# Order of the steps between a linear and a causal attention: fourth powers, causal roots and the first transposes moved

## The chip, the cores and the metric

One Trainium2 chip, all 8 cores, each with its own 16 of the 128 images and no exchange between them. The time is the device time of the slowest core in microseconds (us), median of the runs.

## The reference, cut to what matters

```
h = tokenize(x)                       # 4x4 patches -> 256 tokens of 64 channels for each image
# linear attention of layernorm(h): b = images
qkv = x @ W_qkv + b_qkv;  q, k, v = split(qkv)
q -= mean(q);  k -= mean(k);  q2 = q*q;  k2 = k*k
k2 = l2norm(k2 / (sum(k2) + 1e-7), over the tokens)      # needs sums of fourth powers
q2 = l2norm(q2 / (sum(q2) + 1e-7), over the channels)    # the same
attn = v + q2 @ (k2^T @ v) / sqrt(N);  h += attn @ W_out + b_out
# causal attention and routed experts of layernorm(h)
u = layernorm(h);  n = rmsnorm(u) * ln1_w
q, k, v = n @ wq, n @ wk, n @ wv; rotary positions; causal softmax(q k^T / 4) v
x = u + y @ wo;  out = x + sum over the top 2 of 8 experts of gate * (silu(f@w1)*(f@w3))@w2
h += out
```

## The kernel before

Each core keeps its tokens in SBUF as four groups (t = 0 to 3) of four images, 128 x 512 float32 each. Three stages follow each other and overlap at their borders: tokenizing (a), linear attention (b), causal attention (c), then the experts (d). Every engine has one program for each stage, a Python generator that yields between parts; a string for each engine (`FIRST_TURNS`, L2531 to L2534) says in which order the parts of b and c are issued, one letter for each part. An engine works strictly in the order in which its instructions are issued, and waits on semaphores. So the order in the stage's own list (between its yields) and the string together are the schedule, written by hand.

What one group t passes in the linear attention, by the functions that the steps below name:

- TensorE `transpose_in` brings the tokens into bank 0, ScalarE `transposed` copies them (`ht_ready`) and their squares (`hsq_ready`); VectorE `statistics`, ScalarE `root_scale` (`b_sd`, L1022) and VectorE `inverse_roots` (`b_rstd`) make the scale of the layer norm.
- TensorE `project` writes q, k, v, o; the evictions apply the scale: VectorE `scale_projections` (L1248, counted by `qkv_ready`) one half, ScalarE `scale_second` (L1007, `second_scaled`) the other half, to which GpSimd `add_bias` (L928) adds the bias.
- ScalarE `squares`, VectorE `square_sums` (sums L1213 and L1214, reciprocal `b_f` L1220), GpSimd `scale` (L913, L914): the scaled squares `b_q2n` and `b_k2n`. ScalarE `fourths` squares them again (L1014, L1016).
- TensorE `products` transposes the query squares, multiplies keys with values (L1126) and sums the keys' fourth powers (L1131). ScalarE `products_out` evicts (`b_qt` L991, `b_kvd` L996, two instructions). VectorE `key_norms` (L1225), `query_norms` (sum L1230, lower bound `b_nqm` L1233), ScalarE `root_norms`, TensorE `fold_output` (L1139), VectorE `fold_norms` (reciprocals, then `b_mx` L1265), TensorE `outputs` (L1146), VectorE `finish` (L1272), GpSimd `add_tokens` (L921) and `add_values` (L933), which gives the group's tokens `h2` (`h2_ready`).

The causal attention works ahead for a group in the same way: ScalarE `squares` (L1535), VectorE `statistics` and `variances`, GpSimd `centre` (L1466, tokens less their mean), ScalarE `roots` (`c_rs` L1545, `c_sdm` L1548), GpSimd `normalise` (L1471), VectorE `rms_factor` (reciprocal `c_rr`, L1893), GpSimd `rms_normalise` (L1477), TensorE `use_ut` (L1719, transposes), VectorE `copy_urt` (L1964). Then TensorE projects queries, keys and key sines (L1756) and values (L1746); VectorE rotates them (L1935, L1958); the scores of 12 slots for each group follow, each with a maximum on VectorE (`c_mx`, L1901) and an exponential on ScalarE (L1563).

SP issues the loads of the constants and, once `qc_ready` is 2, the four loads of the query heads `c_qh`. Banks: bank 0 is the linear attention's transpose bank and the causal attention's first score bank `pS[0]`; banks 6 and 7 (`pA`, `pB`) and 1 and 5 are the projections of the linear attention before they are causal banks. So the first causal use of a bank waits for the last linear read of it.

The lines that set the order around the change, in the kernel before:

```
# ScalarE, linear attention        # VectorE, linear attention
squares(2, 2)                      inverse_roots(3)
root_scale(3)                      yield
yield                              square_sums(2)
scale_second(3, (0, 1))            key_norms(1)
fourths(1, 1)                      query_norms(1, 1)
yield                              yield
products_out(1)                    fold_norms(1)
root_norms(1, 1)                   scale_projections(3, (0, 1))
```

Of the kernel before, what the change touches and what calls it, by code (L numbers as in the profile page):

```python
# [44 lines left out]
GROUPS = PAIRS // 2  # L45
# [791 lines left out]
def linear_attention_phase(nc, functions, sem, banks, tile, weights, tokens, h1, h2):  # L837
# [66 lines left out]
    def gpsimd(pool):  # L904
# [5 lines left out]
        def scale(t, u):  # L910
            pool.wait_ge(S["f_ready"], t + 1)
            wait(pool, "qt_mm", t - 1)
            nc.gpsimd.tensor_tensor(tiles(Q2N[u % 2][:]), tiles(Q2[:]), each(F[:, 0:8]), ALU.mult).then_inc(S["scaled_ready"], 1)  # L913
            nc.gpsimd.tensor_tensor(tiles(K2N[u % 2][:]), tiles(K2[:]), each(F[:, 8:16]), ALU.mult).then_inc(S["scaled_ready"], 1)  # L914
# [8 lines left out]
        def add_bias(t, halves):  # L923
            for j in halves:
                pool.wait_ge(S["second_scaled"], 4 * t + (2 * j + 2))
                second = QKV[t % 3][:, 2 * j:2 * j + 2, :, 64:128]
                b = bias[:].rearrange("p (b c) -> p b c", b=4).unsqueeze(1).broadcast_to([128, 2, 4, 64])
                nc.gpsimd.tensor_tensor(second, second, b, ALU.add).then_inc(S["second_ready"], 1)  # L928
# [22 lines left out]
        yield  # L951
        scale(1, 1)
        yield
        scale(2, 2)
        yield
        add_bias(3, (0, 1))
        add_tokens(2, 2)
        yield
        add_values(1, 1)
# [10 lines left out]
    def scalar(act):  # L970
# [94 lines left out]
        squares(2, 2)  # L1065
        root_scale(3)
        yield
        scale_second(3, (0, 1))
        fourths(1, 1)
        yield  # L1070
        products_out(1)
        root_norms(1, 1)
# [14 lines left out]
    def tensor(pe):  # L1087
# [86 lines left out]
        project(3, 1)  # L1174
        yield
        products(1, 1)
        yield
        fold_output(1)
        outputs(1)
        yield  # L1180
        products(2, 2)
# [10 lines left out]
    def vector(dve):  # L1192
# [109 lines left out]
        yield  # L1302
        inverse_roots(3)
        yield
        square_sums(2)
        key_norms(1)
        query_norms(1, 1)
        yield
        fold_norms(1)
        scale_projections(3, (0, 1))  # L1310
        finish(1)
        yield
        query_norms(2, 0)
# [19 lines left out]
def causal_attention_phase(nc, functions, ctx, sem, banks, wpack, cpack, H2, before, flat_loaded):  # L1333
# [307 lines left out]
    def tensor(pe):  # L1641
# [75 lines left out]
        def transpose_four(dst, src, done):  # L1717
            for q in range(4):
                last = nc.tensor.transpose(dst[:, 128 * q:128 * q + 128], src[:, 128 * q:128 * q + 128], c("ident", 128))  # L1719
            last.then_inc(S[done], 1)  # L1720
# [7 lines left out]
        def use_ut(t, u):  # L1728
            pe.wait_ge(S["ur_ready"], t + 1)
            if t == 0:  # L1730
                pe.wait_ge(before["qkv_ready"], 4 * GROUPS)
                pe.wait_ge(before["second_scaled"], 4 * GROUPS)
            wait(pe, "ks_ready", 2 * t)
            wait(pe, "kc_ready", 2 * t)
            transpose_four(pB, UR[u % 2], "ut_mm")

        def use_v(t):
            if t == 0:
# [20 lines left out]
        def first_queries():  # L1759
            pe.wait_ge(S["prep_act"], 4)  # L1760
            pe.wait_ge(S["urt_ready"], 1)
            project_both(0, (pB, pA), "q_mm")

        def first_keys():
            pe.wait_ge(before["ht_ready"], GROUPS)
            pe.wait_ge(before["hsq_ready"], GROUPS)
            project_both(1, first_cos, "k_mm")

        def first_key_sines():
# [89 lines left out]
    def vector(dve):  # L1859
# [100 lines left out]
        def copy_urt(t):  # L1960
            dve.wait_ge(S["ut_mm"], t + 1)
            wait(dve, "k_mm", 4 * t)
            wait(dve, "v_mm", t)
            nc.vector.tensor_copy(URT[:], pB[:]).then_inc(S["urt_ready"], 1)  # L1964

        def router_logits(t):

# [558 lines left out]
def first_schedule(engine):  # L2526
# [1 line left out]
    return ["a"] * (1 + CHUNKS * PAIRS + 3) + list(LAST_CHUNKS[engine].replace(" ", ""))  # L2528


FIRST_TURNS = {"gpsimd": "bbbb cccccccccccccc b bb cccccc b c b cccc b ccccc b ccccccc",  # L2531
               "scalar": "bbbbb cccccc bb cccc b cccc bb ccc b cc b cccccc b cccccccccccc",
               "tensor": "bbbbbb cccccccccccccccc cc b c b cccccc b cc b cccccccccc",
               "vector": "bbb ccccccc b c b ccc b ccccc b cc b c b c b ccccc b c b c b cccccccccc"}  # L2534


def second_schedule(engine):
# [134 lines left out]
```

## Time and profile before

| | us |
|---|---|
| median of 3 runs (lowest, highest) | 539.82 (539.59, 540.14) |
| the profiled execution's own time | 538.87 |
| its span on the slowest core, core 0 | 536.5 |
| TensorE matmul busy in it | 465.3 (87%) |
| VectorE, ScalarE, GpSimd busy | 370.2, 298.6, 286.0 |

The rows below come from this one execution. A row of the timeline gives the start, the time, the engine, the line, the operation, what it writes and reads, and in brackets the idle time of the engine just ahead with what ended it; x4 means that four instructions of a kind are told in one row. Instructions of one engine overlap a little, so a start can lie before the end of the one ahead. PE is TensorE, DVE VectorE, ACT ScalarE, POOL GpSimd. PEclk is the granted clock of TensorE: 1.00 is 2.4 GHz, 0.50 is 1.2 GHz.

### The profile page before, as it was taken

Reading aid. Unit: us, or ns where it says so; the run is one execution under the profiler, and the core shown is the slowest. Engines: PE = TensorE matmul, PEld = TensorE weight load, DVE = VectorE, ACT = ScalarE, POOL = GpSimd, SP = SyncE. Lnnn points to the kernel's source line nnn. Section 1 sums busy time; section 2 is a strip of 40 time slices with the busy share of each in tenths; the row PEclk is TensorE's granted clock in tenths of the full one; section 3 lists DMA queues with packets and bytes.
Section 4 is the critical chain, followed back from the end, with each engine's and each line's share of the span. In section 5 each row is a group of like instructions: output and inputs, shape, how many; then the busy total and the mean of one; then the engine's idle time right before and its main releaser. Section 6 shows DMA issues by size and latency. Waiting matters only on the chain. (4 is left out here: it accounts for less than half of the span.)

```text
span 536.5 us, 11558 instructions; the slowest of 8 cores (529.1 to 536.5 us)
## 1 busy us (share of the span) xinstructions
PE 465.3 (87%) x4197; PEld 283.1 (53%) x4204; DVE 370.2 (69%) x712; ACT 298.6 (56%) x706; POOL 286.0 (53%) x264
## 2 busy tenths in 40 slices
PE   1799999999998977488998999998678799999997
PEld 1354555555553436357877788787423244444443
DVE  2635889988989894869795876976475654544453
ACT  3476676766844653635785596686552533444442
POOL 0058797788522433565454463756391744466650
PEclk9999999999999995759998999999888999999999
DMA  8980041240000006401120030159004255656600
GB/s 231 341 305 2 2 159 60 100 159 1 2 2 2 1 1 165 157 1 40 43 79 2 12 70 2 41 125 179 4 0 90 42 113 130 140 116 147 131 20 21
DMA packets 18951, 43.41 MB, mean 81 GB/s; under 512 B 6992, under 2 KB 7248, under 8 KB 17872
## 3 DMA queue, kind: packets, MB, share of 16 engines
q1 hardware_dynamic: 18896, 42.68, 30.4%
q8 instruction: 34, 0.56, 0.4%
q14 instruction: 21, 0.17, 0.1%
HBM read 37.30 MB, written 1.18 MB: 72 GB/s over the span
## 5 line engine op out<-in xcount | busy, mean ns | idle before, releaser
L2312 PE MATMUL bank<-h,d_wsb 64*128 64x512 f32 x176 | 89.4, 635 | 10.3 <-DVE d_hidden L2370 7.5
L2267 ACT ACTIVATE d_silu<-bank 128x512 f32<-128x512 f32 x88 | 52.3, 597 | 78.4 <-PE bank L2313 73.8
L1450 POOL TENSOR_TENSOR c_pr<-c_pr,c_rsum 128x512 f32<-128x512 f32 x48 | 50.3, 1049 | 55.5 <-DVE c_rsum L1908 55.2
L1563 ACT ACTIVATE c_pr<-bank,c_mx 128x128 f32<-128x128 f32 (+1 forms) x128 | 52.4, 429 | 34.8 <-DVE c_mx L1901 34.6
L2313 PE MATMUL bank<-d_gate_slots,d_wsb 64*128 64x512 f32 x128 | 66.1, 636 | 0.0
L2370 DVE TENSOR_TENSOR d_more_hidden<-d_silu,bank 128x512 f32<-128x512 f32 x56 | 38.4, 685 | 37.5 <-ACT d_silu L2267 37.3
L678 DVE TENSOR_TENSOR a_prod<-bank,a_q 128x512 f32<-128x512 f32 x64 | 43.9, 686 | 24.9 <-PE bank L589 24.2
L2312 PEld LDWEIGHTS bank<-h,d_wsb 64*128 64x128 f32 x176 | 30.1, 191 | 44.9 <-issue 17.8
L437 ACT ACTIVATE a_wbc<-bank 128x512 f32<-128x512 f32 x64 | 34.6, 594 | 33.5 <-PE bank L611 33.3
L2236 POOL TENSOR_TENSOR d_more_hidden<-d_more_hidden,d_gate_slots 128x512 f32<-128x512 f32 x18 | 22.7, 1272 | 46.6 <-DVE d_more_hidden L2370 46.5
L2245 POOL TENSOR_TENSOR d_gate_slots<-h,d_gate_slots 128x512 f32<-128x512 f32 x32 | 41.3, 1301 | 7.6 <-DMA d_gate_slots<-gate_lines 7.6
L686 DVE TENSOR_TENSOR a_vw<-bank,a_wbc 128x512 f32<-128x512 f32 x64 | 43.3, 676 | 1.9 <-issue 0.5
L1901 DVE TENSOR_REDUCE c_mx<-bank 128x2 f32<-128x512 f32 (+1 forms) x48 | 32.5, 681 | 17.0 <-PE bank L1677 13.6
L694 DVE TENSOR_REDUCE a_ag<-a_vw 128x32 f32<-128x512 f32 x64 | 43.1, 675 | 0.0
L2370 DVE TENSOR_TENSOR d_hidden<-d_silu,bank 128x512 f32<-128x512 f32 x32 | 21.9, 686 | 28.8 <-ACT d_silu L2267 28.8
L611 PE MATMUL bank<-a_wt,a_csb 64*64 64x512 f32 x256 | 40.6, 598 | 0.0
L1691 PE MATMUL bank<-c_csb,c_pr 128*128 128x128 f32 x192 | 30.2, 281 | 11.4 <-ACT c_pts L1571 4.6
L1677 PEld LDWEIGHTS bank<-c_kr,c_qh 128*128 128x128 f32 x256 | 31.1, 192 | 6.1 <-issue 6.0
L589 PE MATMUL bank<-a_x,a_w_key 64*64 64x256 f32 x256 | 32.1, 379 | 2.4 <-DVE a_vw L686 2.3
L593 PE MATMUL bank<-a_x,a_w_value 64*64 64x256 f32 x256 | 32.4, 382 | 1.9 <-DVE a_vw L686 1.9
L1677 PE MATMUL bank<-c_kr,c_qh 128*128 128x128 f32 x256 | 33.8, 275 | 0.0
L593 PE MATMUL bank<-a_early,a_w_value 64*64 64x256 f32 x256 | 32.6, 382 | 0.0
(241 smaller groups left out, 1141.1 us busy)
## 6 DMA issues: line engine op xcount, KB each, us to landing
a_x<-in_x SPq DMA_DIRECT2D x4, 2048.0 KB, 12.9
d_gate_slots<-gate_lines SPq DMA_DIRECT2D x16, 512.0 KB, 8.3
a_early<-in_x SPq DMA_DIRECT2D x3, 2048.0 KB, 27.2
d_gate_slots<-gate_lines SPq DMA_DIRECT2D x16, 252.0 KB
a_early<-in_x SPq DMA_DIRECT2D x4, 512.0 KB, 9.4
c_qh<-in_cc SPq DMA_DIRECT2D x4, 512.0 KB, 10.5
c_qh<-c_qc SPq DMA_DIRECT2D x16, 128.0 KB, 2.3
h<-c_ft SPq DMA_DIRECT2D x16, 128.0 KB, 2.4
```

The costliest lines, as they stand in the source:

```text
L593: last_v = nc.tensor.matmul(pV[j % 2][out_rows, o], w_value[rows, out_rows], patch_row(X[tv % BUFFERS][rows], 2 * g + r), start=True, stop ...
L678: nc.vector.tensor_tensor(by_patch(products_of(CHUNKS * t + p)), by_patch(pK[p % 2][:]), over_pixels(Q[t % 2][:, 32 * p:32 * p + 32]), ALU ...
L686: nc.vector.tensor_tensor(VW[j % 2][:], pV[j % 2][:], WBC[j % 4][:], ALU.mult).then_inc(S["vw_ready"], 1)
L694: nc.vector.tensor_reduce(AG[t % 2][:, 32 * g:32 * g + 32], by_patch(VW[j % 2][:]), AX.X, ALU.add).then_inc(S["ag_ready"], 1)
L1450: nc.gpsimd.tensor_tensor(p, p, each(RSUM[n % 4][:, 0:segments], 512 // segments), ALU.mult).then_inc(S["probs_ready"], 1)
L1563: last = nc.scalar.activation(PR[n % 4][:, o], pS[n % 3][:, o], ACT.Exp, bias=MX[n % 3][:, b:b + 1], accum_out=SUM[n % 4][:, b:b + 1])
L1677: last = nc.tensor.matmul(pS[n % 3][:, m:m + 128], q[:, i, o + 128:o + 256], k[i][:, o + 128 * kb:o + 128 * kb + 128], start=False, stop=( ...
L2245: nc.gpsimd.tensor_tensor(gates, F2[u][:], gates, ALU.mult).then_inc(S["xg_ready"], 1)
L2267: nc.scalar.activation(SG[k][:], pH1[own(t, n)][:], ACT.Silu).then_inc(S["silu_ready"], 1)
L2312: nc.tensor.matmul(pH1[own(t, n)][:], wsb[gate_rows, cols], F2[u][gate_rows, :], start=True, stop=True)
L2313: last = nc.tensor.matmul(third(t, n)[:], wsb[up_rows, cols], gated[up_rows, :], start=True, stop=True)
L2370: nc.vector.tensor_tensor(HG[(UNITS * t + n) % RING][:], SG[g % 2][:], third(t, n)[:], ALU.mult).then_inc(S["hh_ready"], 1)
```

## The change

It moves steps and adds or removes no computation.

- ScalarE: the fourth powers of group 1 stand ahead of the scaled evictions of group 3.
- VectorE: the causal attention's slots 7 to 9, with the reciprocal `c_rr` in the last, stand ahead of the part that begins with the key norms of group 1; in that part the evictions of group 3 go ahead of the folding of the norms; the squared sums of group 2 move behind the copy of the first transposed causal tokens; the query norms of group 2 move behind the rotation of the first queries.
- GpSimd: the bias of group 3 is added ahead of the scaling of group 2.
- TensorE: the folding of group 1 joins the part of its products; its outputs come behind the first causal transposes. These go to bank 0 (`pS[0]`) instead of `pB` and wait for the last reads of that bank; the waits for the last evictions go to the first queries. The key sines stand ahead of the products of group 2, and the values ahead of the folding of group 2 instead of behind its outputs.

```diff
 # gpsimd, linear attention
         scale(1, 1)
         yield
+        add_bias(3, (0, 1))
+        yield
         scale(2, 2)
-        yield
-        add_bias(3, (0, 1))
         add_tokens(2, 2)
 # scalar, linear attention
         root_scale(3)
         yield
+        fourths(1, 1)
         scale_second(3, (0, 1))
-        fourths(1, 1)
 # tensor, linear attention
         products(1, 1)
-        yield
         fold_output(1)
+        yield
         outputs(1)
 # vector, linear attention
         inverse_roots(3)
         yield
-        square_sums(2)
         key_norms(1)
         query_norms(1, 1)
-        yield
+        scale_projections(3, (0, 1))
         fold_norms(1)
-        scale_projections(3, (0, 1))
+        yield
+        square_sums(2)
         finish(1)
 # causal attention
             if t == 0:
-                pe.wait_ge(before["qkv_ready"], 4 * GROUPS)
-                pe.wait_ge(before["second_scaled"], 4 * GROUPS)
+                pe.wait_ge(before["ht_ready"], GROUPS)
+                pe.wait_ge(before["hsq_ready"], GROUPS)
...
-            transpose_four(pB, UR[u % 2], "ut_mm")
+            transpose_four(pS[0] if t == 0 else pB, UR[u % 2], "ut_mm")
...
             pe.wait_ge(S["urt_ready"], 1)
+            pe.wait_ge(before["qkv_ready"], 4 * GROUPS)
+            pe.wait_ge(before["second_scaled"], 4 * GROUPS)
             project_both(0, (pB, pA), "q_mm")
 
         def first_keys():
-            pe.wait_ge(before["ht_ready"], GROUPS)
-            pe.wait_ge(before["hsq_ready"], GROUPS)
             project_both(1, first_cos, "k_mm")
...
-            nc.vector.tensor_copy(URT[:], pB[:]).then_inc(S["urt_ready"], 1)
+            nc.vector.tensor_copy(URT[:], (pS[0] if t == 0 else pB)[:]).then_inc(S["urt_ready"], 1)
...
-FIRST_TURNS = {"gpsimd": "bbbb cccccccccccccc b bb cccccc b c b cccc b ccccc b ccccccc",
+FIRST_TURNS = {"gpsimd": "bbbb cccccccccccccc bb b cccccc b c b cccc b ccccc b ccccccc",
                "scalar": "bbbbb cccccc bb cccc b cccc bb ccc b cc b cccccc b cccccccccccc",
-               "tensor": "bbbbbb cccccccccccccccc cc b c b cccccc b cc b cccccccccc",
-               "vector": "bbb ccccccc b c b ccc b ccccc b cc b c b c b ccccc b c b c b cccccccccc"}
+               "tensor": "bbbbb cccccccccccccccc b ccc b c b ccccc b cc b cccccccccc",
+               "vector": "bbb ccccccc b cccc b ccccc b cc bb c b c b ccccc b c b c b cccccccccc"}
```

## Rows read from the trace of the kernel before

**Rows 1.** Span and mean granted clock of cores, three of eight.

```profile
core 0: 536.5 us, clock 0.952
core 1: 529.1 us, clock 0.964
...
core 7: 535.3 us, clock 0.948
```

**Rows 2.** A window, core 0: PE, PEld, DVE, ACT, POOL busy; PEclk, DMA share, GB/s.

```profile
236.00:242.00 6.00, 5.12 (x16) 2.29 (x15) 4.24 (x8) 2.90 (x5) 4.86 (x4) 0.50 0.01 3
```

**Rows 3.** Timeline, core 0, 224 to 229 us: ScalarE's last evictions, and behind them.

```profile
224.81 1.57 ACT L1007 ACTIVATE b_qkv<-bank,b_rstd 128x256 f32<-128x256 f32 x4 [0.58 <-DVE b_rstd L1238]
...
226.25 0.65 ACT L1014 ACTIVATE b_q2s<-b_q2n 128x512 f32<-128x512 f32 x1
...
226.77 0.64 ACT L1016 ACTIVATE b_k2s<-b_k2n 128x512 f32<-128x512 f32 x1
...
227.39 0.31 ACT L1548 ACTIVATE c_sdm<-c_mu,c_eps_rms 128x8 f32<-128x8 f32 x1
227.47 2.08 PE L1126 MATMUL bank<-b_k2n,b_qkv 128*128 128x128 f32 x8 [3.52 <-ACT b_k2s L1016]
...
227.66 1.04 POOL L1471 TENSOR_TENSOR c_u<-c_u,c_rs 128x512 f32<-128x512 f32 x1 [1.79 <-ACT c_rs L1545]
```

**Rows 4.** Timeline, core 0, 231 to 236 us: norms of group 1, causal reciprocal.

```profile
231.08 0.57 ACT L996 ACTIVATE b_kvd<-bank 64x128 f32<-64x128 f32 x2 [2.89 <-PE bank L1131]
...
232.47 0.17 DVE L1233 TENSOR_SCALAR b_nqm<-b_nq 128x8 f32<-128x8 f32 x1
232.56 0.19 DVE L1893 RECIPROCAL c_rr<-c_sdm 128x8 f32<-128x8 f32 x1
...
232.89 1.04 POOL L1477 TENSOR_TENSOR c_ur<-c_u,c_rr 128x512 f32<-128x512 f32 x1 [4.20 <-DVE c_rr L1893]
...
233.27 0.61 DVE L1265 TENSOR_TENSOR b_mx<-bank,b_rk 64x128 f32<-64x128 f32 x2
...
233.91 1.66 DVE L1248 SCALAR_TENSOR_TENSOR b_qkv<-bank,b_rstd,bw_bias 128x256 f32<-128x256 f32 x4
```

**Rows 5.** Timeline, core 0, 233 to 243 us: to the reciprocal for group 3.

```profile
233.94 2.08 PE L1146 MATMUL bank<-b_mx,b_qt 128*128 128x128 f32 x8 [0.86 <-DVE b_mx L1265]
...
235.89 2.49 POOL L928 TENSOR_TENSOR b_qkv<-b_qkv,bw_bias 128x512 f32<-128x512 f32 x2
...
236.95 0.69 DVE L1964 COPY c_urt<-bank 128x512 f32<-128x512 f32 x1 [0.21 <-PE bank L1719]
...
237.79 2.93 PE L1756 MATMUL bank<-c_urt,c_w_in 64*128 64x512 f32 x6 [0.88 <-DVE c_urt L1964]
238.27 0.17 DVE L1233 TENSOR_SCALAR b_nqm<-b_nq 128x8 f32<-128x8 f32 x1
...
239.59 1.28 POOL L933 TENSOR_TENSOR h<-b_o,b_voh 128x512 f32<-128x512 f32 x1
...
239.90 1.29 DVE L1935 TENSOR_TENSOR c_qc<-bank,c_csb 128x512 f32<-128x512 f32 x2 [1.47 <-PE bank L1756]
...
242.62 0.25 DVE L1220 RECIPROCAL b_f<-b_se 128x16 f32<-128x16 f32 x1
```

**Rows 6.** Timeline, core 0: a small VectorE instruction beside a GpSimd addition.

```profile
251.99 1.26 POOL L933 TENSOR_TENSOR h<-b_o,b_voh 128x512 f32<-128x512 f32 x1
252.06 1.22 DVE L1233 TENSOR_SCALAR b_nqm<-b_nq 128x8 f32<-128x8 f32 x1
```

**Rows 7.** Timeline, core 0: outputs of group 2, evictions of group 3.

```profile
247.02 1.16 PE L1146 MATMUL bank<-b_mx,b_qt 128*128 128x128 f32 x8 [0.70 <-DVE b_mx L1265]
...
252.88 0.56 ACT L996 ACTIVATE b_kvd<-bank 64x128 f32<-64x128 f32 x2
```

**Rows 8.** Timeline: the fourth maximum of the scores, on core 0, then on core 1.

```profile
258.96 0.69 DVE L1901 TENSOR_REDUCE c_mx<-bank 128x4 f32<-128x512 f32 x1
...
256.34 0.69 DVE L1901 TENSOR_REDUCE c_mx<-bank 128x4 f32<-128x512 f32 x1 [0.19 <-PE bank L1670]
```

More of the change, by code:

```diff
@@ L1176, in tensor @@
         products(1, 1)
+        fold_output(1)
         yield
-        fold_output(1)
         outputs(1)
@@ L1304, in vector @@
         yield
-        square_sums(2)
         key_norms(1)
         query_norms(1, 1)
+        scale_projections(3, (0, 1))
+        fold_norms(1)
         yield
-        fold_norms(1)
-        scale_projections(3, (0, 1))
+        square_sums(2)
         finish(1)
```

## The prediction

> **What bounds the kernel now.** I read the cores first: six end within 1.2 us of each other, core 7 the first and core 0 the last of them, two some 7 us earlier, core 1 among them; the slowest sets the time [rows 1]. The change touches only the hand-over from the linear to the causal attention, about 222 to 256 us, so next I read the windows there. TensorE is granted 0.50 (1.2 GHz) from 236 to 242, and no engine is busy all the time [rows 2]: this is a chain of short steps, not the work of one engine. The timeline, engine by engine, then shows the chain. After ScalarE's scaled evictions of the last group, 1.57, come the fourth powers of group 1, and only their end lets TensorE start the key products [rows 3]. They take 3.6 us, to their eviction at 231.08 [rows 4]. VectorE waits for that, takes the norms and only then the causal reciprocal at 232.56; so GpSimd's last causal normalisation waited 4.20 us and starts at 232.89, and the transposed tokens are copied at 236.95 [rows 4, 5]. From 241 to 250 VectorE runs almost without a gap; the reciprocal at 242.62 [rows 5] is my mark there. What follows hangs on it up to the fourth maximum of the scores, at 258.96 [rows 8].
>
> **The change, part by part.** Nothing is computed more or less and no DMA issue moves on its queue; SP's loads of the query heads only find their queries ready earlier.
>
> *Fourth powers first.* ScalarE's square root before the scaling ended 0.58 before 224.81, at 224.23 [rows 3]. Its instructions overlap by 0.12 (226.25 + 0.65 against 226.77), so the powers start at 224.11 and 224.63 and end at 225.27, not 227.41: key products 2.14 earlier, evicted from 228.94 to 229.51. The evictions that they displace start at 225.15, and 1.44 later (the distance 224.81 to 226.25) the causal roots: 0.70 earlier, ending at 227.00 [rows 3]. VectorE's evictions of that group go ahead of the folding; they need only data that is long there, and 1.66 us of them [rows 4] now stand ahead of the key norms' product.
>
> *Roots moved up.* The causal reciprocal needs 227.00 only, so it runs at 227.05 instead of behind the norms. GpSimd: centred values times root at 226.96 (227.66 - 0.70), end 228.00, plus 0.13 for the wait on its own result (0.14 from reciprocal to product at 232.75 to 232.89 [rows 4]): last normalisation at 228.13, 4.76 earlier. TensorE's four transposes of it stand behind the folding of group 1 (about 1 us from the eviction at 228.94 to 229.51 and the key norm), take no longer than the 2.08 of eight such products [rows 5], and are done by 233, under VectorE's work. I cost the other bank at nothing: it holds data that ScalarE has read long before, and its wait is met; if it weren't, the query projections would be late next. The two waits that move on to the first queries are for evictions done at 232.1, before the queries can start.
>
> *Biases before scales on GpSimd.* The two bias additions, 2.49 together, start at 229.13 and at 230.35 (1.22 apart) [rows 5]. The scaling of group 2 waits for VectorE's squared sums, now behind the token copy.
>
> *VectorE after that.* The lower bound of the norms at 232.47 - 2.14 = 230.33 [rows 4]; four evictions of 1.66 to 232.1; then two reciprocals (0.19 is one of this size) that overlap, and the fold of 0.61, 232.3 to 232.9 [rows 4]; copy of the transposed tokens at 232.9, 4.05 earlier. Outputs of group 1 on TensorE 232.95 to 235.05 (2.08 [rows 5]). Squared sums follow the copy's start by 0.6 and take 1.5 to the reciprocal (from 241.1, where the rotations end, to 242.62 [rows 5]): 235.05. GpSimd's scaling of group 2 then starts at 235.4 against 233.89, right behind the normalisation [rows 4], so 1.5 later; it ends at 237.45; token sum, then token addition (1.28 [rows 5]) from 238.7 to 239.9, where it ended at 240.87. First queries start at 235.05 instead of 237.79, and the first rotation, 2.11 after that start [rows 5], at 237.2 instead of 239.90. Then the norms of group 2: 238.4, their lower bound at 239.1; GpSimd's addition holds it until 239.9. Squared sums of group 3: reciprocal at 241.5 against 242.62 [rows 5]. **Sum: 2.7 gained at the queries, 1.6 given back through the later scaling and the norms behind the rotations, 1.1 us left.** From there VectorE does the same list in the same order. Key sines and values now go ahead of group 2's and 3's products: 1.0 less on TensorE ahead of the scores, hidden as long as VectorE comes last.
>
> *The unsure term.* VectorE's small tensor_scalar on SBUF operands takes 0.17 alone, but 1.22 when it came 0.07 after the start of a GpSimd addition (251.99 to 253.25) [rows 6], and 0.17 again at 238.27, 0.07 before the next GpSimd addition began and 0.1 before the old one ended [rows 5]. So it waits for the GpSimd instruction that is already running, unless that is at its end. At 230.33 it comes 0.02 ahead of the second bias. Bounds: nothing, or 1.22 + 0.06, about 1.3. I take nothing, as it comes first by these offsets, but 0.02 is within their error. The Trainium skill ("SBUF — State Buffer", "SBUF: two separate sides") says that the pair of ports shared by VectorE and GpSimd is an exclusive lock for a whole instruction, whichever starts first; by that rule, the trace agrees, with the 1.22 above. By the same page the sum would be 1.1 gained or 0, with nothing between.
>
> Against the profiled execution's own 538.87 the sum gives 537.8; that execution is 0.95 below the median shown, so 538.7 for the runs. 0.2% is 1.08 us, about what a measurement of this kernel can tell from no change: the forecast lies on this border.
>
> **Rivals.** (1) *The port costs it.* If the lower bound meets the second bias, it ends at 231.6. The folding ends at 234.0, the copy starts at 234.05, GpSimd's scaling at 236.5, rotations at 238.3, the next lower bound is held until 241.05, and the mark comes at 242.6, as before. Gain 0: 539.8. For it: the 0.02. Against it: 238.27, which slipped through.
> (2) *Slower: TensorE's clock in a wider gap.* Before the outputs of group 2 TensorE idles 0.70 [rows 7]. With the values moved ahead, it idles from 243.9 to 245.9 but for the folding, 1.3 in all, behind work that ended sooner. If it then drops to 1.2 GHz, outputs take 2.08 instead of 1.16 [rows 5, 7], and the products of group 3 some 1.1 of transposes (half of the 2.08) and the 3.6 of [rows 3, 4]. It decides once those products end after ScalarE wants to evict them (252.88 [rows 7]). With rival 1's port wait too: fold 0.5 late, outputs 247.5 to 249.6, products to 254.3, 1.5 late: 541.3. For it: 0.50 [rows 2] after idle stretches. Against it: from 233 TensorE would be busy without a break to 243.9, and the clock returns the sooner. The Trainium skill ("TensorE: Matmul & The Clock Gate", "HAM oscillation — how this bites in real kernels") says that a wait long enough puts the array back to half rate for the work behind it; it speaks for this rival, and the drop of the busy share here is what I would look at.
> (3) *More than forecast.* Core 1 is 2.6 ahead of core 0 at the fourth maximum [rows 8] and 7.4 at the end [rows 1], at a higher mean clock (0.964 against 0.952): a lead can grow when stretches at half clock fall differently. Its lead grew by 4.8; for one stretch at half clock fewer on the slowest core I take about a third of that, an estimate, 1.7: with the 1.1 that gives 537.0. For it, these two cores; against it, six of the eight end within 1.2 us, without it [rows 1].
> (4) That it changes nothing because the hand-over is hidden: the 2.6 of [rows 8] survives to the end, so it isn't.
>
> **How the numbers follow.** Forecast 0.45, port rival 0.25, slower 0.15, more than forecast 0.15. The time is the forecast's, 538.7; its own range is 537.9 to 539.5. The range of 8 in 10 takes in rival 3 at its low end and much of rival 2: 536.9 to 540.8. Faster by over 0.2%: rival 3 and six tenths of the forecast, 0.41 in all; slower: rival 2 and a little, 0.17; within 0.2%: the rest, 0.42.
>
> **What would show it.** On the slowest core: fourth powers end near 225.3; last causal normalisation near 228.1; token copy at 232.9 (234.05 would be rival 1, with 1.3 on the lower bound of the norms); reciprocal before group 3's scaling at 241.5; fourth maximum at 257.9. Rival 2 would show a granted clock of 0.5 between 244 and 252 and TensorE late for the 251.8 at which ScalarE evicts group 3. I am wrong if the token copy comes early and the mark at 242.62 doesn't move, or if the fourth maximum moves and the end doesn't.

## The result and the profile after

The changed kernel takes **542.67 us** (median of 19 runs, 541.13 to 545.49 but for one of 591.93); the kernel before beside it 540.06 (19 runs). The ratio is 1.0042, 95% interval 1.0030 to 1.0054: 2.3 us slower, where 1.1 us of gain was forecast, and above the upper end of the range. The profiled execution took 542.2 with a span of 539.9 on core 3, its slowest. It is 3.3 above the 538.87 of the one before. The ratio leaves out two executions in which one half of the cores lay over 1% behind the other at a lower clock, that of 591.93 and the profiled one, whose slowest core, at a mean clock of 0.943, lies within the 0.937 to 0.946 of the slowest core in the other seventeen.

First the cores of the changed kernel, three of eight, which answer to [rows 1].

```profile
core 0: 535.6 us, clock 0.948
...
core 3: 539.9 us, clock 0.943
...
core 7: 529.2 us, clock 0.960
```

The slowest core has the lowest mean clock. Cores run a little shifted against each other, so from here on times are also given **from the mark of group 1**: the reciprocal `b_f` that ends its squared sums, 220.75 on core 3 here and 220.41 on core 0 of before. To set a time of core 3 beside the prediction, take off 0.34.

Timeline of core 3, 220 to 238 us: what answers to [rows 3, 4], up to the scaling of group 2. In this and the timelines below, rows between those shown are left out.

```profile
220.75 0.25 DVE L1220 RECIPROCAL b_f<-b_se 128x16 f32<-128x16 f32 x1
225.01 0.61 ACT L1016 ACTIVATE b_k2s<-b_k2n 128x512 f32<-128x512 f32 x1
227.39 0.20 DVE L1893 RECIPROCAL c_rr<-c_sdm 128x8 f32<-128x8 f32 x1 [0.51 <-ACT c_sdm L1548]
228.43 1.04 POOL L1477 TENSOR_TENSOR c_ur<-c_u,c_rr 128x512 f32<-128x512 f32 x1
229.43 2.48 POOL L928 TENSOR_TENSOR b_qkv<-b_qkv,bw_bias 128x512 f32<-128x512 f32 x2
229.96 0.69 DVE L1230 TENSOR_REDUCE b_nq<-b_q2s 128x8 f32<-128x512 f32 x1
230.68 1.26 DVE L1233 TENSOR_SCALAR b_nqm<-b_nq 128x8 f32<-128x8 f32 x1
231.85 1.65 DVE L1248 SCALAR_TENSOR_TENSOR b_qkv<-bank,b_rstd,bw_bias 128x256 f32<-128x256 f32 x4
234.30 0.69 DVE L1964 COPY c_urt<-bank 128x512 f32<-128x512 f32 x1
234.33 2.07 PE L1146 MATMUL bank<-b_mx,b_qt 128*128 128x128 f32 x8 [2.20 <-DVE b_mx L1265]
236.88 1.04 POOL L913 TENSOR_TENSOR b_q2n<-b_q,b_f 128x512 f32<-128x512 f32 x1 [4.96 <-DVE b_f L1220]
```

The fourth powers end at 225.62, 2.1 earlier as meant, and GpSimd's last causal normalisation begins at 228.43 (228.09 by the clock of the prediction, which said 228.13). Then the lower bound of the norms, 0.17 in [rows 4], takes 1.26. The second bias addition on GpSimd began at 230.65, 1.22 behind the first; the bound came 0.03 later and ended when that addition did. The copy of the transposed tokens follows at 234.30 instead of 232.9 + 0.34.

Timeline of core 3, 240 to 263 us: what answers to [rows 5 to 8].

```profile
240.37 1.06 DVE L1233 TENSOR_SCALAR b_nqm<-b_nq 128x8 f32<-128x8 f32 x1
242.85 0.25 DVE L1220 RECIPROCAL b_f<-b_se 128x16 f32<-128x16 f32 x1
245.63 0.15 DVE L1225 TENSOR_SCALAR b_nkm<-bank 128x2 f32<-128x2 f32 x1
245.92 0.63 PE L1139 MATMUL bank<-bw_w_out,b_kvd 128*128 128x64 f32 x4 [1.82 <-DVE b_nkm L1225]
247.25 2.07 PE L1146 MATMUL bank<-b_mx,b_qt 128*128 128x128 f32 x8 [0.70 <-DVE b_mx L1265]
249.42 0.69 DVE L1958 TENSOR_TENSOR c_kr<-c_kc,c_ks 128x512 f32<-128x512 f32 x1
253.62 1.91 PE L1670 MATMUL bank<-c_kr,c_qh 128*128 128x128 f32 x8
255.58 0.69 DVE L1901 TENSOR_REDUCE c_mx<-bank 128x4 f32<-128x512 f32 x1 [1.40 <-PE bank L1670]
262.29 0.69 DVE L1901 TENSOR_REDUCE c_mx<-bank 128x4 f32<-128x512 f32 x1 [0.19 <-PE bank L1670]
```

The mark of the prediction, the reciprocal for group 3, is at 242.85: 22.10 from the mark of group 1, against 22.21 before. Of the 2.1 gained at the fourth powers 0.1 is left there. Behind it 3.1 us are lost: the fourth maximum comes 41.53 behind the mark of group 1, against 38.55 on core 0 of before. The windows of core 3 (columns as in [rows 2]) say why.

```profile
244.00:246.60 2.60, 0.73 (x5) 0.52 (x4) 2.02 (x9) 0.79 (x3) 1.97 (x3) 1.00 0.01 3
246.60:256.90 10.30, 9.65 (x44) 9.40 (x45) 7.60 (x19) 6.83 (x18) 4.86 (x5) 0.50 0.00 1
256.90:262.00 5.10, 4.40 (x38) 4.19 (x38) 3.39 (x8) 2.94 (x17) 1.44 (x2) 1.00 0.01 3
```

TensorE did 0.73 us of work in 2.60, then was granted 0.50, that is 1.2 GHz, for 10.3 us; below such a time is called a stretch at half clock. Outputs that took 1.16 in [rows 7] take 2.07; the keys are rotated at 249.42 + 0.69, but the scores that need them wait in TensorE's queue behind the products until 253.6, and VectorE stands idle for 1.40 ahead of the first maximum. Six cores show such a stretch of 6.8 us, two, the slowest, one of 10.2; on the kernel before the cores showed none there or one of 3.4. Over the executions that the ratios use, the slowest core has a mean clock of 0.943 in the changed kernel (17 executions) and of 0.950 in the one before (33, beside the first experiments).

### The profile page after: what moved, and what is told of

The parts are those of the page before. It is cut to its first block and busy times, and to the rows that moved or that the text cites. A ratio compares the mean times of both kernels' runs of the same rounds, so it can differ in the third digit from the quotient of the medians.

```text
span 539.9 us, 11565 instructions; the slowest of 8 cores (529.2 to 539.9 us)
## 1 busy us (share of the span) xinstructions
PE 470.4 (87%) x4204; PEld 288.1 (53%) x4204; DVE 371.3 (69%) x712; ACT 298.8 (55%) x706; POOL 286.2 (53%) x264
## 5 line engine op out<-in xcount | busy, mean ns | idle before, releaser
L2312 PE MATMUL bank<-h,d_wsb 64*128 64x512 f32 x176 | 89.1, 633 | 10.2 <-DVE d_hidden L2370 7.3
L1563 ACT ACTIVATE c_pr<-bank,c_mx 128x128 f32<-128x128 f32 (+1 forms) x128 | 52.4, 428 | 37.4 <-DVE c_mx L1901 37.2
L2370 DVE TENSOR_TENSOR d_more_hidden<-d_silu,bank 128x512 f32<-128x512 f32 x56 | 38.4, 686 | 37.1 <-ACT d_silu L2267 37.0
L678 DVE TENSOR_TENSOR a_prod<-bank,a_q 128x512 f32<-128x512 f32 x64 | 43.9, 685 | 24.9 <-PE bank L589 24.2
L2236 POOL TENSOR_TENSOR d_more_hidden<-d_more_hidden,d_gate_slots 128x512 f32<-128x512 f32 x18 | 22.7, 1271 | 43.3 <-DVE d_more_hidden L2370 43.3
L611 PE MATMUL bank<-a_wt,a_csb 64*64 64x512 f32 x256 | 40.6, 598 | 0.0
L593 PE MATMUL bank<-a_early,a_w_value 64*64 64x256 f32 x256 | 32.6, 382 | 0.0
```

The lines of the kernel that those rows point to most:

```text
L593: last_v = nc.tensor.matmul(pV[j % 2][out_rows, o], w_value[rows, out_rows], patch_row(X[tv % BUFFERS][rows], 2 * g + r), start=True, stop ...
L678: nc.vector.tensor_tensor(by_patch(products_of(CHUNKS * t + p)), by_patch(pK[p % 2][:]), over_pixels(Q[t % 2][:, 32 * p:32 * p + 32]), ALU ...
L1563: last = nc.scalar.activation(PR[n % 4][:, o], pS[n % 3][:, o], ACT.Exp, bias=MX[n % 3][:, b:b + 1], accum_out=SUM[n % 4][:, b:b + 1])
L2312: nc.tensor.matmul(pH1[own(t, n)][:], wsb[gate_rows, cols], F2[u][gate_rows, :], start=True, stop=True)
L2370: nc.vector.tensor_tensor(HG[(UNITS * t + n) % RING][:], SG[g % 2][:], third(t, n)[:], ALU.mult).then_inc(S["hh_ready"], 1)
```

## The experiments

Thirteen kernels, each with 12 executions beside the kernel before, but 11 of a_two and only 6 of b_fourths_fill and of a_three. The time is the median. The kernel before had medians of 539.62 to 540.40 beside them. The ratio weighs every execution that it uses, so it can differ from what the medians say: of a_norms nine took 540.9 to 542.5 and three 536.8 to 537.8. The change in us is the ratio's distance from 1 times 540. The times in the last four columns are from the mark of group 1, and a range is over the eight cores of the profile.

| kernel | time | ratio (95%) | us | lower bound at, takes | scaling of group 2 | mark | fourth maximum |
|---|---|---|---|---|---|---|---|
| before | 540.06 | | | 12.07, 0.17 | 13.50 | 22.21 | 38.6 to 39.6 |
| changed | 542.67 | 1.0042 (1.0030, 1.0054) | +2.3 | 9.93, 1.26 | 16.13 | 22.1 | 39.3 to 41.5 |
| a_norms | 541.53 | 1.0005 (0.9979, 1.0031) | +0.3 | 7.43, 0.19 | 14.36 | 20.3 | 36.8 to 39.7 |
| a_tail_old | 540.99 | 1.0006 (0.9987, 1.0026) | +0.3 | 9.93, 1.26 | 16.13 | 22.1 | 40.2 to 40.9 |
| a_norms_tail | 539.67 | 0.9988 (0.9973, 1.0003) | -0.6 | 7.43, 0.19 | 14.36 | 20.3 | 37.7 to 39.3 |
| a_fill | 540.28 | 0.9998 (0.9981, 1.0015) | -0.1 | 9.93, 1.26 | 16.13 | 22.1 | 38.4 to 40.1 |
| a_norms_fill | 539.26 | 0.9989 (0.9978, 0.9999) | -0.6 | 7.43, 0.19 | 14.35 | 20.3 | 36.7 to 38.3 |
| b_fourths | 537.25 | 0.9960 (0.9939, 0.9981) | **-2.2** | 9.93, 0.17 | 11.36 | 19.1 to 20.1 | 35.5 to 37.4 |
| b_fourths_fill | 537.17 | 0.9944 (0.9923, 0.9965) | **-3.0** | 9.93, 0.17 | 11.35 | 19.1 to 20.1 | 35.5 to 37.4 |
| b_fill | 540.32 | 1.0002 (0.9987, 1.0017) | +0.1 | 12.07, 0.17 | as before | 22.2 | 38.6 |
| b_fourths_bias | 539.51 | 0.9987 (0.9973, 1.0002) | -0.7 | 9.93, 0.17 | 13.8 | 21.0 | 37.3 to 39.6 |
| a_fourths_old | 540.35 | 1.0005 (0.9983, 1.0028) | +0.3 | 12.07, 0.17 | 17.3 | 23.3 | 39.7 to 42.7 |
| a_squares | 537.66 | 0.9969 (0.9940, 0.9998) | -1.7 | 9.93, 1.26 | 11.12 | 21.2 | 37.7 to 40.6 |
| a_two | 540.72 | 1.0007 (0.9991, 1.0022) | +0.4 | 7.43, 0.19 | 11.12 | 20.4 | 36.8 to 39.9 |
| a_three | 537.82 | 0.9960 (0.9946, 0.9975) | -2.2 | 7.43, 0.19 | 11.12 | 19.5 to 20.4 | 36.9 to 38.1 |

The kernels named a_ start from the changed kernel, those named b_ from the one before.

### The port: a_norms

```diff
+        query_norms(1, 1)
         key_norms(1)
-        query_norms(1, 1)
```

> The changed kernel with the query norms of group 1 ahead of its key norms on VectorE, in time that VectorE idles (227.5 to 229.6); the small lower bound then comes ahead of the biases on GpSimd. Theory P (the wait for GpSimd's bias, 1256 ns where it takes 170, eats the gain of the earlier steps): the lower bound takes 0.2, the reciprocal for group 3 comes 1.2 to 1.9 us earlier than in the changed kernel, and what is left of the loss against the kernel before is the clock's: 540.5 to 541.5. Theory C (the loss is TensorE's half clock in the widened gap ahead of the outputs of group 2, whatever VectorE does): the low stretches at 241 to 257 stay, and the time falls by less than 1.5. Rival R (the later scaling of group 2 on GpSimd costs it): that comes as late relative to the token copy as in the changed kernel, and the time doesn't move by more than 0.5.

The lower bound needs the fourth powers alone, so ahead of the key norms it runs 2.5 us earlier, at the very end of a GpSimd product and before the bias additions. Timeline of a_norms, core 0:

```profile
229.99 0.19 DVE L1233 TENSOR_SCALAR b_nqm<-b_nq 128x8 f32<-128x8 f32 x1
231.69 0.16 DVE L1225 TENSOR_SCALAR b_nkm<-bank 128x2 f32<-128x2 f32 x1 [1.51 <-ACT b_kvd L996]
231.88 1.66 DVE L1248 SCALAR_TENSOR_TENSOR b_qkv<-bank,b_rstd,bw_bias 128x256 f32<-128x256 f32 x4
```

0.19 instead of 1.26, and the mark moves from 22.1 to 20.3. Not all of these 1.8 us are the port wait. The evictions of group 3 start at 9.32 instead of 11.10, 1.78 earlier: 1.09 of it is the wait (1.26 less 0.17), the other 0.69 is the sum L1230, which now also runs in idle time of VectorE. Without the wait alone the mark would be near 21.0, an estimate from these rows; the prediction's 241.5 is 21.1. So the port wait is shown as what held the chain against the sum. By the ratios the time is 2.0 us below the changed kernel's, with intervals that overlap a little (0.9979 to 1.0031 against 1.0030 to 1.0054); the median, 541.53, stands at the upper end of what theory P gave. The stretch at half clock stays on seven cores (6.8 us, 10.2 on core 7; 3.4 on core 6). Rival R fell: the scaling of group 2 moved with the chain, and the time moved by more than 0.5.

### The clock: a_tail_old, a_norms_tail, a_fill, b_fill

a_tail_old puts TensorE's string back for its later part, so that key sines and values stand where they stood:

```diff
-"tensor": "bbbbb cccccccccccccccc b ccc b c b ccccc b cc b cccccccccc"
+"tensor": "bbbbb cccccccccccccccc b cc b c b cccccc b cc b cccccccccc"
```

> The changed kernel with TensorE's old order behind the first keys: products of group 2, key sines, folding and outputs of group 2, then the values. VectorE, ScalarE and GpSimd as changed. Theory C: the values fill TensorE's queue where they did before, the low stretches between 244 and 257 go or get shorter, the scores start 1 to 3 us earlier, and the time is that of the kernel before, 539.5 to 540.5, as the port still takes the gain. Theory P alone: 542 to 543, as the VectorE list is the same. Rival R: 542 to 543.

a_norms_tail is both edits.

> Both edits together. Theories P and C: no wait on the lower bound and no new low stretch; the mark (reciprocal for group 3) 1.2 to 1.9 us ahead of the kernel before and the end with it: 538.0 to 539.2. Rival R: the mark may come early, but the fourth maximum of the scores doesn't; 540 or more.

The joint forecast of P and C missed here: the mark came 1.9 earlier than in the kernel before, but seven cores keep a stretch of 6.8 from 22.4 to 24.8 on, one has 3.4, and the time is 539.67, not 538.0 to 539.2, and not clear of the kernel before (1.0003 at the upper end).

a_fill lengthens TensorE's work instead: two matmuls of 128x512 ahead of the folding of group 2 and one of 128x256 ahead of its outputs, into the transpose bank, whose contents have been read; nobody reads what they write.

```diff
+        pe.wait_ge(S["qt_ready"], 3)
+        fill((512, 512))
         fold_output(2)
+        fill((256,))
         outputs(2)
```

> The changed kernel with filling work on TensorE in the gap: two products of 512 columns ahead of the folding of group 2 and one of 256 behind it, into the bank of the query transposes, which nothing reads before it is written again. The output is untouched. Theory C: the clock stays at 1.0 from about 241 to the scores on most cores, the scores start earlier although TensorE has 2 us more to do, and the time is within 1 of the kernel before, 539.5 to 541. If the clock doesn't matter: 542.7 or more, as work is only added.

The theory that the values ahead of the folding open the gap **fell**: in a_tail_old they stand behind the outputs again and all eight cores still drop, for 6.8 us. The time, though, is 1.9 us below the changed kernel's by the ratios, and the intervals don't overlap (1.0026 against 1.0030). None of its cores has the 10.2 that the two slowest of the changed kernel have; why the order shortens the stretch is not shown. Its timeline, core 0:

```profile
242.31 1.13 PE L1756 MATMUL bank<-c_urt,c_w_in 64*128 64x512 f32 x4
246.07 0.63 PE L1139 MATMUL bank<-bw_w_out,b_kvd 128*128 128x64 f32 x4 [2.62 <-DVE b_nkm L1225]
247.40 2.08 PE L1146 MATMUL bank<-b_mx,b_qt 128*128 128x128 f32 x8 [0.70 <-DVE b_mx L1265]
```

The folding waits for the key norm L1225, which VectorE takes only behind the mark, the cosines' rotation and the causal statistics. It can start at 25.2 here and in the changed kernel, at 25.3 in the kernel before: it has not moved. TensorE has ended what stands ahead of it by 22.6 here, and on core 0 of before only just in time, as its queries start earlier and its half clock of the stretch before ends earlier (17.3 to 19.3 in the two changed kernels, 20.6 to 22.7 before). That this opens the gap is my reading of these times. Filling closes it. Timeline of a_fill, core 0 (its lines are 5 to 8 higher; L1138 is the filling), with the window behind:

```profile
243.51 1.94 PE L1138 MATMUL bank<-b_k2n,bw_csb 128*128 128x512 f32 x4
245.57 0.63 PE L1144 MATMUL bank<-bw_w_out,b_kvd 128*128 128x64 f32 x4
246.04 0.65 PE L1138 MATMUL bank<-b_k2n,bw_csb 128*128 128x256 f32 x2
246.91 1.16 PE L1151 MATMUL bank<-b_mx,b_qt 128*128 128x128 f32 x8 [0.21 <-DVE b_mx L1273]
```

```profile
246.00:252.00 6.00, 5.79 (x48) 5.32 (x48) 5.32 (x14) 3.38 (x8) 2.92 (x4) 1.00 0.00 0
```

Beside it the same window of the changed kernel, also core 0, whose mark is at the same time within 0.1:

```profile
246.00:252.00 6.00, 5.30 (x29) 5.11 (x28) 4.95 (x13) 2.94 (x8) 2.47 (x3) 0.56 0.00 0
```

The clock is 1.00 instead of 0.56, 48 matmul records instead of 29 fall into the window, and the time is that of before, although the kernel does more work. Three cores (3, 6 and 7) show a stretch of 3.4 later, from 34.9 to 35.9. The slowest core's mean clock is 0.953 over the executions that the ratio uses.

> Control: the kernel before with the three filling matmuls alone. If filling only takes away a loss that the change brought, this is 539.8 to 540.3, no difference. If filling is a gain by itself (by the shorter half-clock stretches that the kernel before has on some cores), it is 0.3 to 1 us faster, and the recovery seen with it in the changed kernel says less about the change.

b_fill was to be the control, but its edit, like that of b_fourths_fill, holds one filling matmul and not three: only the one of 128x256.

```diff
+        pe.wait_ge(S["qt_ready"], 3)
         fold_output(2)
+        fill((256,))
         outputs(2)
```

This one takes the five stretches of 3.4 away that the kernel before has there, all cores have their fourth maximum at 38.6, and the time does not move (1.0002). What the two of 128x512 would do in the kernel before, where TensorE idles 0 to 0.99 ahead of the folding, no run shows. The 2.4 us that three bring in the changed kernel (1.0042 to 0.9998, intervals apart) go with the clock: the stretches of 6.8 and 10.2 are gone, and nothing else in the chain up to the mark has moved. That filling gains by itself is made unlikely, but not excluded, by b_fill; the pair a_two and a_three below is the second case.

### Both repaired: a_norms_fill

> The changed kernel with the lower norms bound of group 1 issued ahead of the key norms on VectorE (as in a_norms) and three filling matmuls of TensorE before the outputs of group 2 (as in a_fill). Theory (port wait of 1.1 us plus half-clock stretch): both losses are gone, so the lower bound takes about 0.19 us, the reciprocal that ends group 1 comes 1.8 us earlier than in the changed kernel, no stretch at clock .50 begins at 22 to 26 us after group 1's first reciprocal, the fourth maximum of the next group comes about 1.7 us earlier than in a_fill, and the time is 538.0 to 538.8 us, below both kernels. Rival (the gain is given back later, at the experts, whatever the lead there): 539.8 to 540.3.

Neither loss is there, and the best cores have their fourth maximum at 36.7, as forecast. (The second lower bound, of group 2, still meets a token addition and takes 1.1, as in the changed kernel.) The time is 539.26, not the 538.0 to 538.8 of the theory; cores 0, 2 and 3 show a later stretch of 3.4 at half clock, from 32.6 to 32.9 on, which brings their fourth maximum to 38.2 to 38.3. It beats both kernels, the one before but hardly (0.9999 at the upper end).

### One part of the change alone: b_fourths, b_fourths_fill

```diff
+        fourths(1, 1)
         scale_second(3, (0, 1))
-        fourths(1, 1)
```

> The kernel before with one of the changes alone: the second group's fourth powers are issued ahead of the scaling of the last group; roots, biases, tensor order and banks stay. Theory (earlier chain, but TensorE ends its queue earlier as well and then stands before the outputs of group 2 with nothing to do): the mark comes 1 to 2.1 us earlier if the lower bound misses the GpSimd instructions, and a stretch at clock .50 follows on several cores; 539.5 to 541. Rival (the loss comes from the moved roots and values, not from the fourths): 538 to 539, no new stretch at half clock.

> b_fourths with the three filling matmuls before the outputs of group 2. Theory (clock): 0.5 to 1.5 us below b_fourths if b_fourths shows a stretch at clock .50 there, 538.3 to 539.3. Rival (no clock loss in b_fourths): the same as b_fourths within 0.2 us.

This one line in the kernel before is worth **2.2 us**. The theory had the mark right and the time wrong; the rival was right on the clock (stretches of 3.4 on five cores, as before), and the time, 537.25, is below the range of either. Timeline of b_fourths, core 0:

```profile
230.60 0.17 DVE L1233 TENSOR_SCALAR b_nqm<-b_nq 128x8 f32<-128x8 f32 x1
230.68 0.19 DVE L1893 RECIPROCAL c_rr<-c_sdm 128x8 f32<-128x8 f32 x1
231.02 1.04 POOL L1477 TENSOR_TENSOR c_ur<-c_u,c_rr 128x512 f32<-128x512 f32 x1 [2.76 <-DVE c_rr L1893]
232.02 1.04 POOL L913 TENSOR_TENSOR b_q2n<-b_q,b_f 128x512 f32<-128x512 f32 x1
240.74 0.25 DVE L1220 RECIPROCAL b_f<-b_se 128x16 f32<-128x16 f32 x1
243.81 0.63 PE L1139 MATMUL bank<-bw_w_out,b_kvd 128*128 128x64 f32 x4 [0.85 <-DVE b_nkm L1225]
```

The lower bound comes at the same 9.93 as in the changed kernel, but GpSimd stands idle then: it waits for the causal reciprocal behind that very bound. What looked like a wait to be removed (4.20 in [rows 4]) also kept the port free. The scaling of group 2 comes at once behind it, the mark at 20.08, 2.13 earlier than before: all that the fourth powers give. TensorE idles 0 to 1.64 ahead of the folding, 0.85 on this core, instead of 1.82 to 2.51, and no core falls to half clock for more than 3.4 us. The one filling matmul of b_fourths_fill adds nothing that can be told (the intervals overlap, 6 executions).

### Which of the other parts gives it back: b_fourths_bias, a_fourths_old, a_squares

b_fourths_bias is b_fourths with GpSimd's bias of group 3 ahead of the scaling of group 2.

> b_fourths with one more part of the change: GpSimd adds the bias of group 3 ahead of the scaling of group 2; everything else as in the kernel before. Theory (port wait): the lower norms bound of group 1 arrives at 9.93 us after group 1's first reciprocal, within 0.1 us of the start of the second bias addition, and takes about 1.26 us instead of 0.17; the reciprocals and the folding behind it come 1.1 us later, the mark 0.5 to 1.1 us later than in b_fourths, and the time is 537.7 to 538.5. Rival (the wait is only a symptom, slack follows it): the bound takes 1.26 but the mark stays at 20.1 and the time at 537.0 to 537.5.

The theory's place was wrong. The first bound is not touched (0.17), as GpSimd takes the biases only behind `c_ur`. But the scaling of group 2 comes at 13.8 instead of 11.36, 2.4 later for two additions, and its chain meets the port one round later, at the second lower bound (core 4):

```profile
238.13 1.28 POOL L933 TENSOR_TENSOR h<-b_o,b_voh 128x512 f32<-128x512 f32 x1
...
238.35 1.09 DVE L1233 TENSOR_SCALAR b_nqm<-b_nq 128x8 f32<-128x8 f32 x1
```

The mark is 0.9 later and the time, 539.51 against the 537.7 to 538.5 of the theory, no longer stands clear of before (-0.7); its interval overlaps that of b_fourths too.

a_fourths_old is the change without its first part.

> The changed kernel with the fourth powers of group 1 back behind the scaled evictions of group 3: all the other moves of the change, without this one. Theory (the fourth powers are the one part that gains, the others cost about 5 us beside them): the lower bound comes 2.1 us later and misses the bias additions, so its 1.1 us are saved; the mark comes at 22.5 to 24 us after the first reciprocal of group 1 and the time is 541.5 to 544.5, at or above the changed kernel. Rival (the other moves are harmless by themselves and only collide with the earlier fourth powers): 539.5 to 540.5, as before.

The mark is at 23.3, later than before and than changed: the other moves cost 1.1 us there by themselves. In the time this does not show: it is as before (interval 0.9983 to 1.0028), in the rival's range. More under "Still open".

a_squares takes back one line only: group 2's squared sums ahead of the key norms.

```diff
+        square_sums(2)
         key_norms(1)
         query_norms(1, 1)
...
-        square_sums(2)
         finish(1)
```

> The changed kernel with the squared sums of group 2 back ahead of the key norms of group 1 on VectorE, so that GpSimd scales group 2 directly behind its bias additions. Theory (of what the fourth powers gain, the later scaling gives back a part at the queries, as the prediction put it): the scaling of group 2 starts at 11.2 instead of 16.1 us after the first reciprocal of group 1, the port wait of 1.26 us on the lower bound stays, the second lower bound is no longer held by a token addition, and the mark comes 0.5 to 1.5 us earlier than the 22.1 of the changed kernel; with the half-clock stretch that stays the time is 540.5 to 541.8. Rival (the scaling has slack): mark at 22.1, time 542.2 to 542.8.

The scaling starts 5.0 earlier, 0.9 of it reaches the mark, and the port wait of 1.26 stays; so far the theory. But the time, 537.66, is below the range of both, 1.7 below before by the ratio and 3.9 below the changed kernel, far more than the 0.9. The later scaling and the clock are not told apart here: TensorE idles only 0.87 to 1.50 ahead of the folding, and five cores have 3.4 us at half clock, one 6.8. Two still show 10.2; they reach the mark of group 1 some 4 us sooner than the others and so don't set the end. The profiled execution took 542.29, one of the longest of its 12.

### All three: a_two, a_three

a_two has the norms of a_norms and the sums of a_squares; a_three adds the filling.

```diff
+        query_norms(1, 1)
+        square_sums(2)
         key_norms(1)
-        query_norms(1, 1)
...
-        square_sums(2)
```

> The changed kernel with two repairs on VectorE: the lower norms bound of group 1 ahead of the key norms (no port wait) and the squared sums of group 2 directly behind it (scaling of group 2 early). Theory (three costs are the whole loss: port wait, late scaling, clock): the lower bound takes 0.19 us, the scaling of group 2 starts at 11.1 us after group 1's first reciprocal, the mark comes at 19.3 to 20.1, and as the clock is not cared for, 536.5 to 538.5. Rival (a fourth cost in the bank, the tensor order or the queries): mark at 20.3 or later and 538.5 to 540.

> a_two with the three filling matmuls of TensorE before the outputs of group 2. Theory: no half-clock stretch begins at 22 to 26 us after group 1's first reciprocal and the time is at or below b_fourths (537.2): 535.5 to 537.3. Rival (filling adds nothing once scaling and bound are early, as in b_fourths_fill): the same as a_two within 0.4 us.

This pair ran on one chip beside the same runs of before and differs in the three matmuls only: 540.72 against 537.82, by the ratios 2.5 us (intervals apart, though a_three has 6 executions). Without them two cores have 10.2 us at half clock and end last; with them none starts there. The windows of core 3 from 24.2 on, of a_two, then of a_three:

```profile
244.80:255.00 10.20, 9.58 (x44) 9.34 (x45) 7.57 (x19) 6.73 (x18) 4.82 (x5) 0.50 0.00 1
...
242.20:252.40 10.20, 8.03 (x65) 7.25 (x65) 8.79 (x22) 7.07 (x21) 4.86 (x5) 1.00 0.00 1
```

The mark is the same, 20.4, but for one core of a_three at 19.5 and one at 20.1. So an early mark alone is worth nothing here: a_two has it 1.8 earlier than before and is no faster. Both theories missed in time: a_two is above the 536.5 to 538.5 and its rival's 540, a_three 0.5 above its range. That three costs are the whole loss fits the ratios of a_three and b_fourths, both 0.9960; it leaves open why a_two, with the clock's loss alone, is no faster than before. In a_two the sums met the port in turn (1.13 for L1217, beside the first bias), which accounts for most of the distance of its mark from 19.3.

## Why the prediction was wrong

- **What bounds the hand-over** held: a chain of short steps. b_fourths moves its first link by 2.14 and the mark by 2.13.
- **Fourth powers, roots, last causal normalisation** held to 0.05 us.
- **The step that failed first** is the one called the unsure term: "I take nothing". The bound came 0.03 behind the second bias instead of 0.02 ahead and took 1.26. That took the 1.1 us of gain, and the prediction's own sign of being wrong came: the copy 3.0 earlier, the mark 0.1. From there on the chain is the port rival's, step by step, with the 0.34 taken off: copy at 233.96 (234.05), scaling of group 2 at 236.54 (236.5), rotation at 238.12 (238.3), second bound held until 241.09 (241.05), mark at 242.5 (242.6). The Trainium skill ("SBUF — State Buffer", "SBUF: two separate sides") calls the pair of ports that VectorE and GpSimd share an exclusive lock for a whole instruction; the 1.26 here and the 1.06 behind it agree. Two starts that differ by 0.02 in a sum of six terms should have been given even chances, not 0.45 against 0.25. The sum itself was sound: 21.1 from mark to mark against some 21.0 without the wait.
- **The step that made it slower** is the end of the sum, "hidden as long as VectorE comes last", with TensorE's clock at nothing. VectorE did not come last: it idled 1.40 for TensorE at the first maximum, and from the mark to the fourth maximum core 3 took 19.43 against 16.34. Filling the gap brings 2.4 us back.
- **The clock rival**, given 0.15 and 541.3, describes this. The mechanism was right; its gap and its route were mis-sized. It had 1.3 us idle besides the folding; core 3 measured 1.82 + 0.70, core 0 2.51 + 0.70, because "values moved ahead" was taken as the cause: a_tail_old has 2.47 to 2.77 there with the values behind, as TensorE ends early against a key norm that has not moved. And it let the loss reach the end through ScalarE's eviction, 1.5; that eviction is at 253.42, 0.2 late. It went through the scores, queued behind the slowed products, 1.7 late at the first maximum and 3.0 at the fourth. The Trainium skill ("TensorE: Matmul & The Clock Gate", "HAM oscillation — how this bites in real kernels") says that a wait long enough puts the array back to half rate for the work behind it; the 0.50 behind the 2.60 us window and the 1.00 of a_fill agree.
- The argument against it, that TensorE would be busy without a break and the clock return sooner, was true of the stretch before (it ended 17.3 to 19.1 us behind the mark of group 1, against 20.6 to 22.7) and said nothing of the gap behind.
- **The sum's "1.6 given back"** was a warning that was not followed up. Moving the squared sums behind the token copy is, of the parts taken back one at a time, the one whose return brings the kernel below before (a_squares, 0.9969, interval 0.9940 to 0.9998), with the port wait of 1.26 still in it. So the port wait alone does not decide the end.
- **Rival 4, the hidden hand-over**, was dismissed by a wrong reading. Core 1 is 2.6 ahead at the fourth maximum by its own span, but it is 3.6 ahead already at the mark of group 1 (216.80 against 220.41) and from there needs 39.54 where core 0 needs 38.55. The lead comes from earlier and says nothing of the hand-over. Where gains there were small, they stayed hidden: b_fill brings five cores 1 us forward at the fourth maximum and a_two the mark 1.8, and neither is faster.

**Still open:** why the same hand-over gives different ends. In the profiled execution of a_squares cores 3 and 5 have the fourth maximum at the same 37.7, but end at 310.5 and 319.3. The windows of core 3, then of core 5, in the experts' stage:

```profile
370.00:432.00 62.00, 47.77 (x314) 25.09 (x314) 39.33 (x79) 32.94 (x61) 35.39 (x30) 0.94 0.18 43
...
370.00:432.00 62.00, 47.87 (x264) 24.04 (x263) 34.38 (x65) 29.57 (x54) 34.62 (x28) 0.80 0.16 37
```

Same busy time, 0.94 against 0.80 of the clock, 314 matmuls against 264. How often TensorE falls to half clock there differs between cores of one execution by more than the whole change is worth, and the slowest of eight sets the time. Over the executions that the ratios use, the mean of the eight spans is 533.8 in a_norms against 535.0 in the kernel before, the slowest span 538.4 against 538.2. This is at least a part of why marks and whole times don't rank the kernels alike, a_fourths_old above all, and no run here tells what sets it.

## What to carry to other kernels

Move one link of a chain at a time: the single line is worth 2.2 us, and the moves made around it to use the freed time filled the idle moments that kept the shared port free, and let TensorE finish early only to wait and then work at half clock. When a change lets TensorE finish sooner, look for what it waits for next; if that has not moved, the gain turns into idle time and then into clock, and either that wait or the gap has to go too. Where two starts on VectorE and GpSimd come within 0.1 us of each other by the sum, treat it as a coin and put the small instruction elsewhere. A control has to hold the same added work: one matmul is not the control of three.

## What the runs showed of the hardware that was not expected

- 0.03 us are enough for a wait of 1.1. The same VectorE instruction at the same 9.93 took 0.17 with GpSimd idle and 1.26 with an addition begun 0.03 earlier. With 0.1 left of a running GpSimd addition it took 0.17 (238.27 in [rows 5]).
- Three matmuls whose results nobody reads bring 2.4 us (changed kernel) and 2.5 us (a_two).
- The idle time ahead of a group of matmuls goes with the half clock behind it, but does not settle it. Over the eight cores TensorE idles ahead of the folding of group 2, and the stretches behind are, in us:

| kernel | idle | half clock behind |
|---|---|---|
| before | 0 to 0.99 | none or 3.4 |
| b_fourths | 0 to 1.64 | none or 3.4 |
| a_two | 0.54 to 1.39 | 3.4 to 10.2 |
| a_squares | 0.87 to 1.50 | 3.4 to 10.2 |
| changed | 1.82 to 2.51 | 6.8 or 10.2 |
| a_tail_old | 2.47 to 2.77 | 6.8 |
